# The difference and the sum of the third group-ternary matrix, from VectorE to GpSimd

**Profiler page.** How to read it: one execution, slowest core, us unless ns; L and a number is a source line. 1 busy time by engine, 2 the same in 40 slices (tenths; PEclk the granted TensorE clock), 3 DMA queues, 4 the chain that set the end, 5 groups by cost and what they waited for, 6 DMA issues and landing times. The chain is left out here.

```text
span 250.9 us, 2983 instructions; the slowest of 8 cores (248.8 to 250.9 us)
## 1 busy us (share of the span) xinstructions
PE 195.1 (78%) x920; PEld 133.6 (53%) x920; DVE 176.6 (70%) x397; ACT 146.8 (59%) x324; POOL 91.7 (37%) x110
## 2 busy tenths in 40 slices
PE   8973287767599999993566769698999999585593
PEld 2441222223488788862533428536986899232292
DVE  4639999998827341648998975599789963656633
ACT  8298867787757354570326587859537553157442
POOL 4122947750100221444337443097578461000100
PEclk9996579999659999997558999999999999959978
DMA  6999920001997444230040000000019200000000
GB/s 150 304 339 340 323 89 5 0 0 69 275 309 266 128 127 125 78 152 1 3 167 1 0 0 3 0 0 0 4 42 278 99 3 0 0 3 0 1 0 21
DMA packets 4783, 23.24 MB, mean 93 GB/s; under 512 B 536, under 2 KB 664, under 8 KB 3104
## 3 DMA queue, kind: packets, MB, share of 16 engines
q1 hardware_dynamic: 4768, 23.06, 28.8%
HBM read 22.93 MB, written 0.13 MB: 92 GB/s over the span
## 5 line engine op out<-in xcount | busy, mean ns | idle before, releaser
L900 PE MATMUL bk<-hAT,ringT 128*128 128x256 f32 x112 | 28.7, 406 | 0.0
L476 POOL TENSOR_TENSOR ssm<-ssm 128x512 f32<-128x512 f32 x16 | 21.5, 1349 | 12.2 <-ACT ssm L729 12.1
L900 PEld LDWEIGHTS bk<-hAT,ringT 128*128 128x128 f32 x112 | 23.0, 207 | 3.5
L1583 DVE TENSOR_TENSOR t<-th,bk 128x256 f32<-128x256 f32 x19 | 8.0, 419 | 23.0 <-ACT th L769 23.0
L900 PE MATMUL bk<-busy 128*128 128x512 bf16 x75 | 23.1, 458 | 1.2 <-DVE busy L1373 1.2
L900 PE MATMUL bk<-ringT,ar 128*128 128x256 f32 x88 | 22.5, 381 | 0.1
L490 POOL TENSOR_TENSOR ar<-t,ar 128x256 f32<-128x256 f32 x11 | 8.9, 815 | 37.1 <-ACT ar L761 20.0
L900 PE MATMUL bk<-ssm,ident 128*128 128x512 f32 x34 | 19.1, 655 | 1.6 <-DVE ssm L1565 1.6
L1560 DVE TENSOR_TENSOR_SCAN ssm<-bk,ssm 128x512 f32<-128x512 f32 x16 | 19.3, 1208 | 0.0
L900 PE MATMUL bk<-ar,hAT 96*128 96x512 bf16 (+1 forms) x24 | 8.8, 454 | 11.9 <-DVE ssm L1565 7.6
L900 PE MATMUL bk<-stage,lead 128*128 128x512 f32 x32 | 17.4, 655 | 0.0
(11 more groups left out here) (331 smaller groups left out, 525.3 us busy)
## 6 DMA issues: line engine op xcount, KB each, us to landing
ringT<-in_w SPq DMA_DIRECT2D x14, 384.0 KB, 3.2
ssm<-in_wq SPq DMA_DIRECT2D x1, 2048.0 KB, 13.8
ringT<-in_wo SPq DMA_DIRECT2D x1, 2048.0 KB, 10.9
kT<-in_q3u SPq DMA_DIRECT2D x1, 1024.0 KB, 8.0
stage<-in_q7g SPq DMA_DIRECT2D x1, 1024.0 KB, 11.5
stage<-in_q7u SPq DMA_DIRECT2D x1, 1024.0 KB, 13.6
kT<-in_q3g SPq DMA_DIRECT2D x1, 1024.0 KB, 17.6
val<-in_q3d SPq DMA_DIRECT2D x1, 1024.0 KB, 20.1
```

What stands on the lines that cost most here:

```text
L476: g.tensor_tensor(two(ssm_u[:, n % NU, :]), bcs[:, n % NB, :].unsqueeze(1).broadcast_to([P, 2, S]), sdu[:, :, :], ALU.mult).then_inc(*sig( ...
L900: return t_.matmul(dst, lhsT, rhs, start=start, stop=stop, skip_group_check=True)
L1583: v.tensor_tensor(out2, th[:, c % 2, :], bank[:, S:], ALU.mult).then_inc(*sig(K, "t2", c))
```

**Old kernel.**

| | before |
|---|---|
| median time | 252.73 us |
| lowest time | 252.02 us |
| profiled execution: its own time | 252.58 us |
| profiled execution: span of its slowest core | 250.9 us |
| PE busy | 195.1 us (78%) |
| DVE busy | 176.6 us (70%) |
| ACT busy | 146.8 us (59%) |
| POOL busy | 91.7 us (37%) |

**Computes.**

```python
def ternary_quant(w_fp32, g=64):
    w = w_fp32.astype(bf16)
    w_g = w.reshape(-1, g)
    scale = clip(mean(abs(w_g), axis=-1, keepdims=True), 1e-08, None)
    q = clip(round(w_g / scale), -1, 1)
    w_hat = (q * scale).reshape(w.shape)
    return w + stop_gradient(w_hat - w)          # the difference and the sum, both in bf16
...
wq_gu = ternary_quant(w_gate_up)                 # first and second matrix: gate, up
...
wq_p = ternary_quant(w_proj)                     # third matrix: q7d in the kernel, 128x2048 on chip
return einsum('bsh,dh->bsd', rms_norm(silu(gate) * up), wq_p)
```

**Patch.** For the third matrix alone, GpSimd does the difference and the sum behind its two products, and VectorE's `rounded` returns at once. The planned times of the added operations are one and two steps of `GS` = 1.54 us behind the mask product. ScalarE's copy of the third matrix waits for GpSimd's last sum.

```diff
@@ GpSimd, group_ternary, n in range(3), j in range(4)
                         yield t + 0.4 + GS * 2
                         pool.wait_ge(*at(K, "ss", n, j))
                         g.tensor_tensor(m1, m1, sg, ALU.mult).then_inc(*sig(K, "q", n, j))
+                        if n == 2:
+                            w = quarter(q7b[n], j)
+                            yield t + 0.4 + GS * 3
+                            pool.wait_ge(*at(K, "q", n, j))
+                            g.tensor_tensor(m1, m1, w, ALU.subtract).then_inc(*sig(K, "d", n, j))
+                            yield t + 0.4 + GS * 4
+                            pool.wait_ge(*at(K, "d", n, j))
+                            g.tensor_tensor(w, w, m1, ALU.add).then_inc(*sig(K, "q7", n, j))
@@ ScalarE, copy7
-                    act.wait_ge(*at("g7.dve", "q7", n, 3))
+                    act.wait_ge(*at("g7.pool" if n == 2 else "g7.dve", "q7", n, 3))
@@ VectorE
             def rounded(n, j):
                 K = "g7.dve"
+                if n == 2:
+                    return
                 m1, w = group_scratch(n, j)[2], quarter(q7b[n], j)
```

**Forecast.** TensorE was taken to set the pace in the third attention. GpSimd takes what VectorE gives back; TensorE's wait of about 0.95 us, partly absorbed, leaves some 0.5 us: 253.0 us expected, between 251.3 and 255.0.

**Outcome.** New time over old: 1.0144, so slower.

The changed kernel took 256.14 us in the median (255.64 to 256.28), against 252.73 us: a ratio of 1.0144, with a 95% interval of 1.0098 to 1.0191. Forecast were 253.0 us and a range of 251.3 to 255.0 us.

The account below looks back on a forecast made before the run.

Parts of the forecast that it names:

- TensorE sets the pace late in the attention: Third attention from 206.41 us: TensorE's records stand end to end, about 2.2 us a head pair, with no idle time.
- VectorE's rounding there costs nothing: VectorE's rounding at 205 to 208 us lies beside TensorE's work, so taking it away should give nothing.
- the last pair delays nothing: GpSimd's last two added operations come after the last head pair's normalisation and were to cost no time.
- the first quarter's two operations mostly fill idle time: On GpSimd, the first quarter's difference and sum, about 1.15 us each, were to fall mostly where it idles.
- 1.26 us of load: VectorE near 192 us: the sum's 1.26 us, with the 0.41 us difference, counted in 1.6 us leaving VectorE.
- the second pair delays the first normalisation: On GpSimd, the second quarter's two operations move the first normalisation from 190.43 to about 192.3 us.
- the 0.95 us forecast: TensorE's first transposes, at 192.26 us before, were to wait about 0.95 us for the first normalisation.
- what the prediction had left over: Some 0.5 us of TensorE's loss was to remain after its later wait for ScalarE absorbed part.
- some of TensorE's loss is taken up again later: TensorE's wait for ScalarE at 197 us, 0.4 us in the timeline, was to absorb part of its loss.
- The slower end that the prediction named: Added GpSimd operations stretch to 1.4 us, every early normalisation is late, TensorE stalls 3 to 5 us: 258 us.
- the gain without GpSimd's delay: Taking the eight operations off VectorE was to gain about 0.5 us if GpSimd delayed nothing.

**Why the prediction was wrong.**

The main cause of the measured outcome is where the operations of the first two quarters stand in GpSimd's list. With all eight still on GpSimd, but those two pairs behind the attention's last normalisation, the kernel took 250.61 us, 2.0 us less than the kernel before beside it (252.63 us, ratio 0.9916); where the change put them it took 256.14 us, ratio 1.0144. So the change has a gain of 2.0 us and a loss of some 5.5 us in it. Against the kernel before, what was lost lies in the 16-head attention: from GpSimd's first sign product of the third matrix, the mark, to VectorE's residual at the attention's end, the slowest core took 39.47 us for 35.95. Below, a pair is the difference and the sum of one quarter of the matrix.

- That TensorE sets the pace late in the attention, and that VectorE's rounding there costs nothing, held: the transposes of two head pairs followed each other by 2.20 us before (206.41 and 208.61 us) and by 2.19 us after (209.29 and 211.48 us). So did the step that the last pair delays nothing: GpSimd ran it from 209.49 us on, right behind the last normalisation (208.59 us).
- That the first quarter's two operations mostly fill idle time failed, and it is the first of two steps that decided the miss. GpSimd did idle there, but the sum ran while VectorE scaled the small attention's probabilities, and that scaling took 1.51 us instead of 0.62. With this pair put late it took 0.62 us again. Before the change the two engines met as well: VectorE's sum at 192.84 us, which the prediction reads as 1.26 us of load, ran beside a GpSimd product, and the same sum took 0.42 us at 205.91 us, with GpSimd idle. TensorE waited 0.58 us for the scaling, and with the first pair in its early place and the second put late the kernel took 254.08 us, 3.5 us above the 250.61; within the attention that was 0.4 us on the one core that kept its clock and 2.2 us on the others. The Trainium skill, SBUF — State Buffer, section Who interferes with whom, says that VectorE in a two-port mode and GpSimd hold a shared port pair for a whole instruction and the later one blocks; a `tensor_scalar`, which the scaling is, can enter such a mode. The trace agrees, as the two scalings ended 0.15 us behind a sum of 1.24 us that had begun between their start and their end; no run here shows in which mode they ran.
- That the second pair delays the first normalisation was right in kind, but the delay was mis-sized. It was put at 1.9 us, and was 3.47 us counted from the mark: 2.46 us from the two operations (1.23 us from start to start, not 1.15, as each waits for the one ahead), 0.92 us handed on from the scaling, 0.55 us from a power (GpSimd's inverse square root of a short row) that took 1.55 us instead of 1.00, less 0.45 us of slack. With the second pair early and the first late it was 2.0 us, TensorE waited 0.87 us, close to the 0.95 us forecast, the attention ended 0.5 us later than before, which is what the prediction had left over, and the kernel took 253.29 us. With both early TensorE waited 2.10 us.
- What the sum had no term for is TensorE's clock, the second deciding step. The granted clock fell behind the waits: on 13 of the 16 cores of the two profiled kernels with the first pair early it fell during the twelve score products that follow the wait for the scaling, and on none of the 32 cores of the four kernels without that wait. In the kernel with only the first pair early, seven cores lost it and took 37.4 us from the mark to the attention's end, one kept it and took 35.63 us: some 1.8 us for the clock. In the changed kernel all eight cores lost it, six during the score products (4.51 us for 2.83) and two behind the wait of 2.10 us, with a granted clock of 0.58 over the next 4 us. These two ended the attention 1.5 us later than the six (39.45 against 37.94 us) and were the slowest. The Trainium skill, TensorE: Matmul & The Clock Gate, section HAM oscillation — how this bites in real kernels, tells of a kernel in which waits for data between groups of matmuls throw the engine back to the low clock each time. The trace agrees in kind, with the 0.58 behind the wait of 2.10 us; but the waits in the page's kernel are longer than these, and on the six cores the clock fell behind waits of at most 0.58 us.
- That some of TensorE's loss is taken up again later held: with the second pair alone early the first transposes came 1.15 us late against before and the attention's end 0.5 us; in the changed kernel it was 2.6 and 2.0 us on the six cores. The forecast of 253.0 us adds 0.27 us to the 252.73 of before, less than the 0.5 us that its own sum had left.
- The slower end that the prediction named, operations stretched to 1.4 us and a stall of 3 to 5 us, did not come: the added operations took 1.15 to 1.24 us where it mattered, and the stall was 2.10 us. The early normalisations did come late.
- That the gain without GpSimd's delay would be about 0.5 us failed by its scope. In the attention it was 0.7 us, near enough. The other 1.3 us came behind it: from the attention's end to the end of its span a core took 36.7 to 37.6 us before, while seven of eight took 35.9 to 36.0 us with both pairs late (the eighth, the slowest of that execution, took 37.65 us) and all eight took 35.8 to 36.0 us with the operations left out. Before, five cores lost that in the last feed-forward, whose residuals were 13.2 us apart for 12.1, with products of 0.41 us for 0.28 on the slowest core; the other three lost it in the two blocks ahead. There it is the clock again: from 239 to 242 us the granted clock was 0.51 to 0.60 on these five cores, and 1.00 on a core that escaped (237 to 240 us there). Why cores escape with both pairs late or left out is not settled, so the 1.3 us are measured but not explained.

Also open is why the fourth power took 1.55 us: it did so in both kernels with the first pair early and took 1.0 us in all others, so it comes with that pair, but the trace names no releaser.

**What to carry to other kernels.**

An engine with idle time is not free at each place of its list: look at what stands behind the inserted work, how much slack that has, and what the other engines run at that moment. Work whose result is wanted only much later belongs behind the last operation that someone waits for; here that turned 3.4 us of loss into 2.0 us of gain. Where TensorE is held up between dense stretches, price the products behind the wait at the low clock as well as the wait, as one of the outcomes.

**What the runs showed of the hardware that was not expected.**

- The clock's fall differs among the cores of one execution that run the same list with the same waits: with the first pair alone early, seven of eight cores ran the twelve score products in 4.51 us, and one in 2.83 us, behind the same 0.58 us wait.
- A wait of 0.58 us, with one more of 0.16 us and one of 0.23 to 0.32 us behind it, was followed by a fall on 13 of 16 cores. With the second pair alone early, a wait of 0.87 us ahead of the transposes was not, on any of the eight cores.
- A GpSimd operation of 128x512 bf16 that waits for the one ahead of it started 1.23 us behind it, and one that doesn't wait, 1.10 us.
